# Loop edges of TensorE and VectorE moved inside a stage, ScalarE's scaled copies put before the first tanh, one addition fewer behind the third stage's q, in an RK4 recurrence

### What does this kernel compute?

```python
def _derivative(q, p, drive, coupling, bias):
    i_couple = jnp.tanh(q) @ coupling.T
    dq = q - q ** 3 / 3.0 - p + drive + i_couple + bias
    dp = EPSILON * (q + ALPHA - BETA * p)
    return (dq, dp)
def _rk4_step(q, p, drive, coupling, bias):
    dq1, dp1 = _derivative(q, p, drive, coupling, bias)
    dq2, dp2 = _derivative(q + 0.5 * DT * dq1, p + 0.5 * DT * dp1, drive, coupling, bias)
    dq3, dp3 = _derivative(q + 0.5 * DT * dq2, p + 0.5 * DT * dp2, drive, coupling, bias)
    dq4, dp4 = _derivative(q + DT * dq3, p + DT * dp3, drive, coupling, bias)
    q_next = q + DT / 6.0 * (dq1 + 2 * dq2 + 2 * dq3 + dq4)
    p_next = p + DT / 6.0 * (dp1 + 2 * dp2 + 2 * dp3 + dp4)
    return (jnp.clip(q_next, -CLAMP, CLAMP), jnp.clip(p_next, -CLAMP, CLAMP))
...
(_, _), q_trace_tbn = jax.lax.scan(scan_fn, (q0, p0), drive_tbn)   # q0 = p0 = cond_2048, drive = x
x = x + jnp.swapaxes(q_trace_tbn, 0, 1)
```

### What was edited?

TensorE's loop now turns between the MID outputs' use of the MID tanh parts and of the HIGH ones: begin_stage is the part ahead of that place, end_stage the part behind it, and the stage that is cut is always one on buffer 0 (stages 0 and 2). VectorE's loop turns after the last add_lanes of a step, ahead of the clip of q and of make_last of MID, which changed places; the cubic of stage 0 comes after make_last of HIGH, its base after the first take_lanes. On ScalarE the scaled copy of m (way) comes ahead of the LOW tanh in stages 0 to 2. On GpSimd, p4 and last_force come before m_twice and m_most, and one subtraction is new (gain_less). On VectorE two operations behind the last Q[3] (gain_three, gain) and the old ends[3] become most_end, which needs no Q[3], and a new ends[3]. The clip of p0 comes behind the HIGH take_lanes.

```diff
@@ -201,43 +202,54 @@
             eng.wait_ge(coupling_loaded, 16 * CH)
             eng.wait_ge(parts_made, PARTS * CH)
             eng.wait_ge(lanes_turned[LOW][0], 1)
-            with eng.Fori(0, 2 * T) as pair:
-                count = eng.snap(pair + 1)
-                for i in range(2):
-
-                    eng.wait_ge(act_ready[LOW][i], count)
-                    for k in range(FIRST[MID]):
-                        to_low(i, k)
-
-                    eng.wait_ge(lanes_turned[MID][i], count)
-                    eng.wait_ge(parts_ready[LOW][i], count)
-                    for k, w in LOW_TO_HIGH:
+            def begin_stage(i, count):
+
+                eng.wait_ge(act_ready[LOW][i], count)
+                for k in range(FIRST[MID]):
+                    to_low(i, k)
+
+                eng.wait_ge(lanes_turned[MID][i], count)
+                eng.wait_ge(parts_ready[LOW][i], count)
+                for k, w in LOW_TO_HIGH:
+                    to_group(MID, i, k, w)
+                eng.wait_ge(lanes_turned[HIGH][i], count)
+                for k, w in LOW_TO_HIGH[:BEFORE]:
+                    to_group(HIGH, i, k, w)
+                eng.wait_ge(act_ready[MID][i], count)
+                for k in range(FIRST[MID], FIRST[HIGH]):
+                    to_low(i, k)
+                eng.wait_ge(act_ready[HIGH][i], count)
+                for k in range(FIRST[HIGH], CH):
+                    mm = to_low(i, k)
+                mm.then_inc(lanes_ready[LOW][i], 1)
+                eng.wait_ge(parts_ready[MID][i], count)
+                for k in range(FIRST[MID], FIRST[HIGH]):
+                    for w in range(PARTS):
                         to_group(MID, i, k, w)
-                    eng.wait_ge(lanes_turned[HIGH][i], count)
-                    for k, w in LOW_TO_HIGH[:BEFORE]:
-                        to_group(HIGH, i, k, w)
-                    eng.wait_ge(act_ready[MID][i], count)
-                    for k in range(FIRST[MID], FIRST[HIGH]):
-                        to_low(i, k)
-                    eng.wait_ge(act_ready[HIGH][i], count)
-                    for k in range(FIRST[HIGH], CH):
-                        mm = to_low(i, k)
-                    mm.then_inc(lanes_ready[LOW][i], 1)
-                    eng.wait_ge(parts_ready[MID][i], count)
-                    for k in range(FIRST[MID], FIRST[HIGH]):
-                        for w in range(PARTS):
-                            to_group(MID, i, k, w)
-                    eng.wait_ge(parts_ready[HIGH][i], count)
-                    for k in range(FIRST[HIGH], CH):
-                        for w in range(PARTS):
-                            mm = to_group(MID, i, k, w)
-                    mm.then_inc(lanes_ready[MID][i], 1)
-                    for k, w in LOW_TO_HIGH[BEFORE:]:
-                        to_group(HIGH, i, k, w)
-                    for k in range(FIRST[MID], CH):
-                        for w in range(PARTS):
-                            mm = to_group(HIGH, i, k, w)
-                    mm.then_inc(lanes_ready[HIGH][i], 1)
+
+            def end_stage(i, count):
+                eng.wait_ge(parts_ready[HIGH][i], count)
+                for k in range(FIRST[HIGH], CH):
+                    for w in range(PARTS):
+                        mm = to_group(MID, i, k, w)
+                mm.then_inc(lanes_ready[MID][i], 1)
+                for k, w in LOW_TO_HIGH[BEFORE:]:
+                    to_group(HIGH, i, k, w)
+                for k in range(FIRST[MID], CH):
+                    for w in range(PARTS):
+                        mm = to_group(HIGH, i, k, w)
+                mm.then_inc(lanes_ready[HIGH][i], 1)
+
+
+            begin_stage(0, 1)
+            with eng.Fori(1, 2 * T) as pair:
+                end_stage(0, pair)
+                begin_stage(1, pair)
+                end_stage(1, pair)
+                begin_stage(0, eng.snap(pair + 1))
+            end_stage(0, 2 * T)
+            begin_stage(1, 2 * T)
+            end_stage(1, 2 * T)
         @block.scalar
         def _(eng):
...
@@ -270,25 +282,25 @@
                     eng.activation(square[s][:, :, :], Q[s][:, :, :], ACT.Square).then_inc(square_ready[s], 1)
-                make_act(LOW, 0)
                 eng.wait_ge(m0_ready, step)
                 make_way(way0, m0, BETA * K, way0_ready)
+                make_act(LOW, 0)
                 make_act(MID, 0)
                 make_act(HIGH, 0)
                 make_square(1)
-                make_act(LOW, 1)
                 eng.wait_ge(m2_ready, step)
                 make_way(way2, m2, BETA * K, way2_ready)
+                make_act(LOW, 1)
                 make_act(MID, 1)
                 make_act(HIGH, 1)
                 make_square(2)
-                make_act(LOW, 2)
                 eng.wait_ge(m3_ready, step)
                 make_way(way3, m3, 2.0 * BETA * K, way3_ready)
+                make_act(LOW, 2)
                 make_act(MID, 2)
                 make_act(HIGH, 2)
                 make_square(3)
...
@@ -351,6 +363,9 @@
                     subtract(m2, Q[1], p2, m2_ready)
                     subtract(gain_one, Q[1], Q[0], gain_one_ready)
+                    eng.wait_ge(gain_one_ready, step)
+                    subtract(gain_less, gain_one, Q[0], gain_less_ready)
+
                     eng.wait_ge(way2_ready, step)
                     add(p3, p0, way2, p3_ready)
...
@@ -358,18 +373,18 @@
                     eng.wait_ge(p3_ready, step)
                     subtract(m3, Q[2], p3, m3_ready)
                     subtract(gain_two, Q[2], Q[0], gain_two_ready)
+                    eng.wait_ge(way3_ready, step)
+                    add(p4, p0, way3, p4_ready)
                     eng.wait_ge(m3_ready, step)
                     add(m_mid, m2, m3, m_mid_ready)
+                    eng.wait_ge(p4_ready, step)
+                    subtract(last_force, forced, p4, last_force_ready)
                     eng.wait_ge(m_mid_ready, step)
                     add(m_twice, m_mid, m_mid, m_twice_ready)
-                    eng.wait_ge(way3_ready, step)
-                    add(p4, p0, way3, p4_ready)
                     eng.wait_ge(m_twice_ready, step)
                     add(m_most, m_twice, m0, m_most_ready)
-                    eng.wait_ge(p4_ready, step)
-                    subtract(last_force, forced, p4, last_force_ready)
                     wait_q(2, step)
                     subtract(m4, Q[3], p4, m4_ready)
                     eng.wait_ge(m4_ready, step)
...
@@ -472,27 +487,36 @@
                 eng.scalar_tensor_tensor(of_group(made, g), of, AHEAD[s], of_group(base[s], g),
                                          ALU.mult, ALU.add).then_inc(q_ready[g][s], 1)
-            for g in range(2):
-                make_rest(g, 0, 1)
-                make_last(g, 0, 1)
-
-            with eng.Fori(0, T) as t:
-                step = eng.snap(t + 1)
-
-                first, second = eng.snap(t * 2 + 1), eng.snap(t * 2 + 2)
-                third = eng.snap(t * 2 + 3)
-
-
+            def count(value):
+                return value if isinstance(value, int) else eng.snap(value)
+
+            def clip_q(step):
+                eng.wait_ge(q_ready[HIGH][3], step)
+
+                eng.wait_ge(out_made, step)
+                eng.tensor_scalar(Q[0][:, :, :], U[:, :, :], -CLAMP, CLAMP,
+                                  ALU.max, ALU.min).then_inc(q_clipped, 1)
+
+            def take_step(t, is_first):
+                step = count(t + 1)
+
+                first, second = count(t * 2 + 1), count(t * 2 + 2)
+                third = count(t * 2 + 3)
+
+
+                if not is_first:
+                    clip_q(count(t))
+                make_last(MID, 0, first)
                 make_rest(HIGH, 0, first)
-                make_cubic(0, step)
                 eng.wait_ge(force_ready, step)
                 eng.wait_ge(q_clipped, step)
                 make_end(ends[0], force, 0.5 * DT / BETA, Q[0], ends_ready[0])
                 make_last(HIGH, 0, first)
+                make_cubic(0, step)
+
+
+                take_lanes(LOW, 0, first)
                 make_base(0, step)
-
-
-                take_lanes(LOW, 0, first)
                 make_end(far_end, force, DT / BETA, Q[0], far_end_ready)
                 add_lanes(LOW, 0, step, first)
                 eng.wait_ge(m0_ready, step)
...
@@ -535,9 +559,9 @@
                 take_lanes(LOW, 2, second)
-                eng.wait_ge(gain_one_ready, step)
+                eng.wait_ge(gain_less_ready, step)
                 eng.wait_ge(gain_two_ready, step)
-                make_end(gain_both, gain_two, 2.0, gain_one, gain_both_ready)
+                make_end(gain_both, gain_two, 2.0, gain_less, gain_both_ready)
                 add_lanes(LOW, 2, step, second)
                 take_lanes(MID, 2, second)
                 make_rest(LOW, 1, second)
...
@@ -552,18 +576,14 @@
                 make_rest(MID, 1, second)
                 add_lanes(HIGH, 2, step, second)
```

(40 more changed lines are left out.)

### What does the profiler show before the change?

How to read it: one execution, slowest core, us unless ns; L and a number is a source line. 1 busy time by engine, 2 the same in 40 slices (tenths; PEclk the granted TensorE clock), 3 DMA queues, 4 the chain that set the end, 5 groups by cost and what they waited for, 6 DMA issues and landing times.

```text
span 7179.8 us, 1134740 instructions
## 1 busy us (share of the span) xinstructions
PE 6877.9 (96%) x524288; PEld 6489.0 (90%) x524288; DVE 6195.1 (86%) x38426; ACT 2080.0 (29%) x10261; POOL 3127.1 (44%) x9732
## 2 busy tenths in 40 slices
PE   8999999999999999999999999999999999999999
PEld 7999999999999999999999999999999999999998
DVE  8888888888888888888888888888888888888888
ACT  3222222222222222222222222222222222222222
POOL 3444444444444444444444444444444444444444
PEclk9999999999999999999999999999999999999999
DMA  0000000000000000000000000000000000000000
GB/s 28 4 6 4 4 4 4 6 4 4 4 6 4 4 4 4 6 4 4 4 4 6 4 4 4 6 4 4 4 4 6 4 4 4 4 6 4 4 4 4
DMA packets 39465, 37.91 MB, mean 5 GB/s; under 512 B 4640, under 2 KB 38432, under 8 KB 39456
## 3 DMA queue, kind: packets, MB, share of 16 engines
q1 hardware_dynamic: 39456, 37.80, 1.7%
HBM read 21.01 MB, written 16.78 MB: 5 GB/s over the span
## 4 chain that ended last, share of the span: by engine, by line
PE 63%; DVE 17%; issue 8%; POOL 7%; ACT 5%; DVEq 0%; DMA 0%; SPq 0%; POOLq 0%
PE lanes L195 31%; PE lanes L184 31%; ACT act_words L266 4%; DVE turned L455 2%; POOL p L311 2%; POOL m_most L311 2%; DVE U L472 2%; POOL last_force L314 2%; DVE act_words L433 2%; DVE Q L472 2%; DVE gain L561 2%; DVE current L461 1%; DVE gain_both L450 1%; ACT way L256 1%; DVE ends L450 1%
## 5 line engine op out<-in xcount | busy, mean ns | idle before, releaser
L195 PE MATMUL lanes<-parts,act_words 128*24 128x96 bf16 (+1 forms) x393216 | 4568.1, 201 | 3.4 <-issue 3.2
L195 PEld LDWEIGHTS lanes<-parts,act_words 128*24 128x24 bf16 x393216 | 4302.8, 92 | 162.9 <-issue 80.5
L184 PE MATMUL lanes<-whole,act_words 128*8 128x96 f32 x131072 | 3609.4, 246 | 294.4 <-issue 128.4
L184 PEld LDWEIGHTS lanes<-whole,act_words 128*8 128x8 f32 x131072 | 2586.0, 90 | 523.7 <-ACT act_words L266 322.0
L266 ACT ACTIVATE act_words<-Q 128x24 f32<-128x24 f32 (+1 forms) x4608 | 1016.7, 221 | 3823.9 <-DVE Q L472 3823.9
L455 DVE STREAM_TRANSPOSE turned<-lanes 128x96 f32<-128x96 f32 (+1 forms) x6144 | 1629.0, 265 | 293.0 <-PE lanes L184 199.7
L427 DVE TENSOR_TENSOR act_words<-act_words 128x24 f32<-128x24 f32 (+1 forms) x6146 | 1245.6, 203 | 379.5 <-ACT act_words L266 318.8
L433 DVE TENSOR_TENSOR act_words<-act_words 128x24 f32<-128x24 f32 (+1 forms) x6146 | 1438.9, 234 | 0.1
L314 POOL TENSOR_TENSOR m<-Q,p 128x64 f32<-128x64 f32 x2048 | 669.3, 327 | 1407.1 <-DVE Q L472 1398.2
L311 POOL TENSOR_TENSOR p<-p,way 128x64 f32<-128x64 f32 x1536 | 489.9, 319 | 1707.1 <-ACT way L256 1707.1
L461 DVE TENSOR_REDUCE current<-turned 128x24 f32<-128x72 f32 (+1 forms) x4096 | 897.1, 219 | 53.0
(11 more groups left out here) (37 smaller groups left out, 3168.1 us busy)
## 6 DMA issues: line engine op xcount, KB each, us to landing
x_in<-in_x SPq DMA_DIRECT2D x128, 128.0 KB, 2.1
out<-x_out SPq DMA_DIRECT2D x128, 128.0 KB, 1.8
rows<-in_L_cond_coupling SPq DMA_DIRECT2D x8, 320.0 KB, 6.9
whole<-in_L_cond_coupling SPq DMA_DIRECT2D x8, 192.0 KB, 5.3
Q<-in_cond SPq DMA_DIRECT2D x1, 32.0 KB, 1.7
bias_col<-in_L_cond_bias SPq DMA_DIRECT2D x1, 4.0 KB, 1.9
```

Of the source, the lines that this page charges most:

```text
L184: mm = eng.matmul(lanes[LOW][j * LANES:j * LANES + B, 0:cols], act_words[i][:, k, 0, :], whole[:, k, j * cols:(j + 1) * cols], start=k == ...
L195: mm = eng.matmul(lanes[g][j * LANES:j * LANES + PARTS * B, 0:cols], held, parts[w][:, k, at + j * cols:at + (j + 1) * cols], start=(k, w) ...
```

### How long did it take before?

| | before |
|---|---|
| median of 3 runs | 7192.81 us (7184.06 to 7195.32) |
| profiled execution, its own time | 7181.59 us |
| its span | 7179.8 us |
| TensorE matmul busy | 6877.9 us, 96% |
| VectorE busy | 6195.1 us, 86% |
| GpSimd busy | 3127.1 us, 44% |
| ScalarE busy | 2080.0 us, 29% |
| chain of waits, by engine | PE 63%, DVE 17%, issue 8%, POOL 7%, ACT 5% |
| granted TensorE clock | 1.00 |

### What did the forecast say?

TensorE was taken as the bound, 13.30 us of a 13.97 us step; of the other 0.67 us, waiting, 0.57 us was to come back: 512 x 0.57 = 290 us, so about 6900 us, range 6790 to 7030.

### Did it help?

Change in run time: -4.6%.

| | before | after |
|---|---|---|
| median of 4 runs | 7193.44 us (7184.06 to 7195.32) | 6862.06 us (6851.95 to 6864.54) |
| span of the profiled execution | 7179.8 us | 6849.5 us |
| TensorE matmul busy | 6877.9 us, 96% | 6654.9 us, 97% |
| VectorE busy | 6195.1 us, 86% | 6257.6 us, 91% |
| chain of waits | PE 63%, DVE 17%, issue 8%, POOL 7%, ACT 5% | PE 97%, issue 3% |

The ratio after to before is 0.9539, with a 95% interval of 0.9523 to 0.9556. That is 331 us, or 331 / 512 = 0.65 us a step.

What follows compares the result with a forecast made beforehand.

Steps and rivals of the forecast that it cites:

- The floor: TensorE's step without waiting: four stages at 3.11 us and two loop edges at 0.43 us make 13.30 us.
- Most of the 0.67 us of waiting lies in stage 3: Of each step's 0.67 us of waiting, most is in stage 3, where VectorE idles 0.33 us for last_force.
- The edge costs the same in either place: TensorE's loop edge, moved from behind stages 1 and 3 into stages 0 and 2, still costs about 0.43 us.
- Moving TensorE's edge returns little by itself: The new place of TensorE's loop edge brings little time; it changes who waits, with no edge after the LOW chain.
- Stages 0 and 1 lose some 0.2 us each to VectorE's queue: Stages 0 and 1 each wait some 0.2 us for VectorE's queue; stage 0's new edge hides part of that.
- last_force 1.2 us earlier: GpSimd starts last_force about 1.2 us earlier, estimated because its copy no longer waits for the LOW tanh.
- The VectorE operation taken out lies on the path: One VectorE operation fewer behind Q[3] in stage 3 shortens the path; no size of its own was given.
- The way to a slower end: VectorE's own queue binds, nothing returns, its moved loop edge adds 0.24 us a step: 7316 us; chance of slower 0.07.

### Why was the prediction right, and where it was not?

The forecast was 6900 us, 6790 to 7030, and the kernel took 6862.06 us. A step has four stages, 0 to 3, each one product with the coupling matrix; an edge is the place where an engine's loop turns.

**The main cause.** In stage 3 of every step VectorE had to wait 0.33 us for last_force, the force of that stage. GpSimd made it too late, because the scaled copy that it needs stood behind the LOW tanh in ScalarE's queue: the copy's input was ready at 3008.15 us of the trace (3007.83 + 0.32), and the copy began at 3009.70. In the changed kernel they are 5612.19 and 5612.23. Between p4, which GpSimd makes from the copy, and last_force it still runs one addition, as it did before. With the new order of ScalarE and GpSimd alone, and nothing else changed, the kernel took 6901.13 us instead of 7185.31: 284 us less, where the whole change brought 331. In that run the wait, 172.3 us over the span before, is gone, and TensorE and its issue time hold the whole chain of waits.

The new order also moved the other scaled copies, but nothing waited on those: the wait for last_force was VectorE's only one for GpSimd, and the m that GpSimd makes from each p waited for q in each of 1536 cases, and not for p. What the wait did was to make VectorE late behind Q[3], the q of stage 3, and it is not the only thing that did: with the wait left in (173.3 us over the span) and only the VectorE operations behind Q[3] made fewer, the kernel took 7049.84 us, 135 less. Nor is the missing line enough by itself. With TensorE's loop alone moved it is missing too, and the kernel took 7050.65 us: last_force is just in time there (ready at 5611.54 us, used at 5611.57), and the chain of waits still goes through it and the operations behind Q[3]; VectorE holds 41% of that chain.

**The floor: right.** The prediction took 3.11 us for a stage without waits and 0.43 us for each of two loop edges of TensorE, 13.30 us a step. The changed kernel's step takes 13.32 us by its timeline, and TensorE and its issue time hold the whole chain of waits. This cap is why the parts do not add up: alone, the new order brought 284 us, VectorE's operations 135 and TensorE's loop 131, and all three with VectorE's loop 331.

**Most of the 0.67 us of waiting lies in stage 3: wrong by the prediction's own rows.** Less the floor of 3.11 us, and 0.43 us more where an edge lies, stages 0 to 3 waited 0.19, 0.18, 0 and 0.30 us of their 3.30, 3.72, 3.11 and 3.84. Stage 3 has under half of the 0.67 us. That the cure lay there all the same is because the waits of stages 0 and 1 came from it, as below.

**The edge costs the same in either place: right.** Behind a stage it showed as a gap of 0.24 us and 0.45 us between starts (3.56 against 3.11 us). Inside, the gap is 0.16 us, and the pair of stages takes 3.45 + 3.22 = 6.67 us, as with the edge behind a stage (3.11 + 3.56). The stage with the edge is 0.34 us longer than the floor, and the next one, on the other buffer, 0.1 us longer; where that 0.1 us comes from was not found. The Trainium skill, Advanced Engine Details and Errata (Control Flow Timing), gives about 108 ns for a compare-and-branch. Both the gap and the loss measured here are larger. Runtime: NRT & Kernel Launch in the Trainium skill (Instruction fetch mechanics) says that a taken branch whose target is outside the fetched window stalls for a fetch; no run here shows whether this is the rest.

**Moving TensorE's edge returns little by itself: wrong.** With TensorE's loop alone moved, the kernel took 7050.65 us instead of 7181.3, 131 us less. The step compared the edge's price in two places and found it equal. It missed that waiting can lie under an edge, or behind it. In stage 3, which fell from 3.84 to 3.42 us, the edge at the end is gone (0.45 us) and so is TensorE's wait for the late tanh in the middle (the last 140 matmuls begin 1.82 us after the opening instead of 2.08). In their place TensorE waits some 0.3 us at the end for the next stage's tanh of LOW (1.60 us from the last 140 matmuls to the next opening, against 1.30). The other three stages carry an edge more than before and are only 0.14 us longer together (10.27 against 10.13 us), so some 0.3 us of waiting there is gone. That VectorE catches up while TensorE turns its loop is the likely reason; no run takes it apart. In the changed kernel, where little waiting is left, putting the loop back cost only 0.0076 of the time of before (0.9615 against 0.9539), about 55 us.

**Stages 0 and 1 lose some 0.2 us each to VectorE's queue: the loss was there, but it did not last.** The prediction kept part of it, which is why it brought back only 0.57 us of 0.67 a step; measured are 0.65. VectorE entered these stages late from stage 3. With the new order of ScalarE and GpSimd alone stage 0 fell from 3.30 to 3.12 us and stage 1 from 3.72 to 3.59, with VectorE's instructions untouched. With VectorE's operations behind Q[3] alone made fewer, they fell to 3.10 and 3.65, while stage 3 kept its length.

**last_force 1.2 us earlier: too small.** Against the opening of stage 3 it moved from 0.54 us behind to 1.01 us ahead, 1.55 us. Nothing hung on the size, since VectorE asks for it later than that.

**The VectorE operation taken out lies on the path: right only while there is waiting.** Alone it brought 135 us. On top of the new order it brought 0.9603 against 0.9578, some 18 us, with intervals that just overlap.

**The way to a slower end did not come, but a part of it is there.** The prediction named a rival in which VectorE's loop edge adds a gap to each step. The edge lies ahead of the clip of q, and a gap of 0.23 us is there in the changed kernel:

```profile
5605.37 0.20 DVE L497 TENSOR_SCALAR Q<-U 128x64 f32<-128x64 f32 x1 [0.23 <-DVE U L487]
```

The profile puts the gap down to the add before. How much of it is the edge is not known: in the kernel before another operation lay between this add and the clip (3000.90, 3001.00 and 3001.10 us), and now none does. It costs nothing in the changed kernel's chain, where VectorE has a share of 0%. Where TensorE's edge lay behind the stage, VectorE's new loop together with its new order (stage 0, the clip of p0) made the kernel 26 us slower (6904.32 us with them, 6877.98 without, on one chip).

### What carries over to other kernels?

A short wait on an engine that is nearly full can cost more than its length. Here 0.33 us in one stage held up three, and with it gone a step took 0.55 us less (284 / 512). Look first for such a wait on an engine that feeds the bound one, and for the producer whose operation could come earlier at no cost. Once the bound engine holds the whole chain, take the sum of its own work and its loop edges as the floor: parts that each bring 130 us alone bring some 20 to 55 us there. A loop edge cost TensorE the same in either place here, but a wait that falls in the same place can lie under it: look at what each engine waits for there before and after it is moved.

### What was not expected of the hardware?

TensorE's loop edge showed a smaller gap inside a stage (167.1 us over 1024 edges in all, 0.16 us each) than in front of a stage's first float32 matmul (252.8 us, 0.25 us each, in the changed kernel with TensorE's loop put back). Yet a pair of stages took 6.67 us either way (the edge behind a stage, with only the new order of ScalarE and GpSimd and VectorE's shorter additions: 3.11 + 3.56 us). So the idle time that the profile shows at an edge was less than the edge cost, and the smaller gap was not the cheaper edge.
